# A fused attention and feed-forward kernel: both layer normalizations and half of the square roundings move to ScalarE, and two transposes move one step later in TensorE's order

**Profile.** One profiled execution on the slowest core, in us unless ns is written; L12 is line 12 of the kernel. 1 busy time (PEld: TensorE's weight loads), 2 busy tenths in 40 slices (PEclk: granted clock), 3 DMA queues, 4 the chain that ended last, 5 costly groups with the idle time before them and its releaser, 6 DMA issues.

```text
span 2114.7 us, 51473 instructions
## 1 busy us (share of the span) xinstructions
PE 1832.6 (87%) x15606; PEld 1435.1 (68%) x15606; DVE 1415.0 (67%) x2988; ACT 1007.2 (48%) x2401; POOL 785.4 (37%) x594
## 2 busy tenths in 40 slices
PE   2679888988988998888898889889888988989995
PEld 2347776767766776776776677677767767767765
DVE  3767676667666667766666776766677666667642
ACT  1135455545544554545455554555545554554551
POOL 4123333344343434433334443333344333334312
PEclk9589999999999999999999999999999999999997
DMA  3112222212222211222221222222122222212110
GB/s 102 53 37 73 73 76 69 67 47 71 75 73 71 67 56 61 72 72 77 68 67 45 74 74 72 77 68 68 54 66 72 73 76 69 67 50 68 64 40 13
DMA packets 169074, 138.44 MB, mean 65 GB/s; under 512 B 29673, under 2 KB 160283, under 8 KB 169019
## 3 DMA queue, kind: packets, MB, share of 16 engines
q1 hardware_dynamic: 169040, 138.00, 20.3%
HBM read 22.73 MB, written 10.91 MB: 16 GB/s over the span
## 4 chain that ended last, share of the span: by engine, by line
PE 50%; DVE 21%; issue 15%; ACT 6%; POOL 6%; DVEq 1%; SPq 1%; DMA 0%; POOLq 0%; ACTq 0%
PE bank L1060 26%; PE slot L1011 10%; PE bank L1032 6%; DVE row_max L758 6%; DVE x L775 4%; PE slot L1013 3%; POOL act_T_low L478 3%; ACT probsT L603 2%; PE bank L1052 2%; DVE stats L763 2%; POOL var_eps L471 2%; POOL rstd L473 1%; ACT o_normT_high L571 1%; DVE o_norm L814 1%; ACT relu_T L632 1%
## 5 line engine op out<-in xcount | busy, mean ns | idle before, releaser
L603 ACT ACTIVATE probsT<-slot 128x333 f32<-128x333 f32 (+1 forms) x1536 | 585.5, 446 | 576.7 <-PE slot L1013 576.4
L758 DVE TENSOR_REDUCE row_max<-slot 128x2 f32<-128x666 f32 (+1 forms) x768 | 628.8, 843 | 173.0 <-PE slot L1013 172.7
L1013 PEld LDWEIGHTS slot<-diagonal,ident_bf 128*128 128x128 bf16 (+1 forms) x3072 | 335.7, 109 | 137.6
L1013 PE MATMUL slot<-diagonal,ident_bf 128*128 128x128 bf16 (+1 forms) x3072 | 417.0, 218 | 0.0
L1011 PE MATMUL slot<-k_aug,q_aug 105*128 105x333 bf16 (+1 forms) x1536 | 363.7, 319 | 15.1 <-DVE row_max L758 12.5
L1011 PE MATMUL slot<-q_aug,k_aug 108*128 108x333 bf16 (+1 forms) x1536 | 369.7, 324 | 5.1 <-DVE row_max L758 5.1
L478 POOL TENSOR_TENSOR act_T_low<-relu_T,act_T_high 128x666 fp32r<-128x666 f32 x128 | 206.1, 1610 | 289.9 <-DVE act_T_high L901 289.9
L1032 PE MATMUL bank<-probsT,v_sb 128*32 128x333 f32 (+1 forms) x3072 | 244.3, 450 | 2.2 <-DVE w1T_low L665 2.2
L504 POOL TENSOR_TENSOR qk<-qk,qk_parts 128x666 f32<-128x666 f32 x64 | 93.7, 1465 | 407.6 <-DVE qk_parts L859 407.6
L1060 PE MATMUL bank<-w2T,act_T_high 128*128 128x256 f32 (+1 forms) x768 | 196.4, 293 | 20.6 <-POOL act_T_low L478 19.9
L519 POOL TENSOR_TENSOR x<-x,h_mid 128x768 f32<-128x768 f32 x32 | 58.2, 1819 | 349.9 <-DVE x L823 349.9
(11 more groups left out here) (122 smaller groups left out, 3350.0 us busy)
## 6 DMA issues: line engine op xcount, KB each, us to landing
q_aug<-qk_parts SPq DMA_DIRECT2D x768, 41.6 KB, 2.2
k_aug<-qk_parts SPq DMA_DIRECT2D x768, 41.6 KB, 2.2
v_sb<-v_next SPq DMA_DIRECT2D x32, 768.0 KB, 4.1
h_old<-h_bias SPq DMA_DIRECT2D x32, 384.0 KB, 2.7
imgA<-x_dram SPq DMA_DIRECT2D x32, 256.0 KB, 3.9
out_dram<-x SPq DMA_DIRECT2D x32, 256.0 KB
imgB<-x_dram SPq DMA_DIRECT2D x32, 128.0 KB, 3.6
imgB<-x_dram SPq DMA_DIRECT2D x32, 112.0 KB, 2.8
```

The source lines that it names most:

```text
L603: last = act.activation(probsT[0:rows(t), h % RING, t, :], slot[k][0:rows(t), i, 0:S], ACT.Exp, scale=slope(h))
L758: dve.tensor_reduce(row_max[0:rows(t), (p // 2) % 2, t, 2 * (p % 2):2 * (p % 2) + 2], slot[k][0:rows(t), :, 0:S], AX.X, ALU.max).then_inc( ...
L1013: last = pe.matmul(slot[k][0:rows(t), i, here], ident_bf[0:rows(t), 0:rows(t)], diagonal[0:rows(t), int(what == "exp"), 0:rows(t)], start= ...
```

**Starting point.**

| what | value |
|---|---|
| median of 3 runs (lowest, highest) | 2112.42 us (2111.35, 2112.54) |
| profiled execution | 2116.46 us, its span 2114.7 us |
| TensorE matmul busy | 1832.6 us (87%) |
| VectorE busy | 1415.0 us (67%) |
| ScalarE busy | 1007.2 us (48%) |
| GpSimd busy | 785.4 us (37%) |
| mean granted TensorE clock | 0.949 of full speed |

**Task.**

```python
h = clip(|x[i,j] - x[i+1,j+1]| + |x[i,j+1] - x[i+1,j]|, 0, 1)   # _L0_tok_ref, written out
h = jnp.concatenate([h, txt], axis=1)                        # (32, 333, 256)
h = h + _L0_attn_ref(_layernorm(h, axis=-1), W_qkv, b_qkv, W_out, b_out)
h = h + _L0_ffn_ref(_layernorm(h, axis=-1), fast_b, w_fc, w_proj, u, v, gate)

def _layernorm(x, axis=-1, eps=1e-05):
    m = jnp.mean(x, axis=axis, keepdims=True)
    v = jnp.var(x, axis=axis, keepdims=True)
    return (x - m) / jnp.sqrt(v + eps)
...
h = _bitlinear(x, w_fc) + gate * (x @ v.T @ fast_b.T @ u.T)  # _L0_ffn_ref, hidden 1024
r = jnp.maximum(h, 0.0)
return _bitlinear(r * r, w_proj)
```

**Patch.** The normalizations move from VectorE to ScalarE. There they are `Identity(scale * x + bias)` with scale = rstd and bias = -mean * rstd, so GpSimd makes two more small tiles for each (`neg_mean`, `shift`). ScalarE normalizes to `x2` at the end of step 5 and to `xn` at the end of step 14 (VectorE did so ahead of the general work of step 5 and at the end of step 15). In TensorE's order `otok0` goes to step 6, where `x2t0` was, and `x2t0` and `x2t1` both go to step 7, around `v01`. For square pairs 0 and 4 ScalarE now writes the rounded high part with a second Square, and VectorE's copy is left out; pairs 2 and 6 stay as they were. The square of pair 0 goes from step 9 to step 10. Ahead of the loop the statistics of the first image come before the weights' split on VectorE, and `make_rstd(0, 0)` before the broadcasts on GpSimd.

```diff
@@ -52,8 +52,8 @@
     3: [("qk1", "next"), ("proj0", "prev")],
     4: [("proj1", "prev"), ("qk2", "next")],
     5: [("pv0", "own"), ("mt2", "own")],
-    6: [("x2t0", "prev"), ("qk3", "next")],
-    7: [("x2t1", "prev"), ("v01", "next"), ("otok0", "own")],
+    6: [("otok0", "own"), ("qk3", "next")],
+    7: [("x2t0", "prev"), ("v01", "next"), ("x2t1", "prev")],
     8: [("ffn0", "prev"), ("ffn1", "prev")],
     9: [("pv1", "own"), ("ffn2", "prev"), ("mt3", "own")],
     10: [("otok1", "own"), ("ffn3", "prev"), ("v2", "next")],
...
@@ -67,7 +67,7 @@
            6: ["w1t0"], 7: ["w1t1"], 8: ["w1t2"], 9: ["w1t3"], 11: ["scale2"],
            14: ["w2t0", "w2t1"], 15: ["w2t2", "w2t3"]}
 
-SQUARE_STEPS = {9: 0, 11: 2, 12: 4, 13: 6}
+SQUARE_STEPS = {10: 0, 11: 2, 12: 4, 13: 6}
 
 USES = [use for s in range(STEPS) for use in GENERAL[s] + [(name, "weights") for name in WEIGHTS.get(s, ())]]
 BANKS = 2
...
@@ -468,13 +471,20 @@
             def make_rstd(k, n):
 
                 wait_alone(pool, moments_done[k], n + 1)
-                pool.tensor_scalar(var_eps[:, k, :], moments[:, k, :, 1], EPS, None, ALU.add).then_inc(eps_added[k], 1)
-                pool.wait_ge(eps_added[k], n + 1)
+                pool.tensor_scalar(var_eps[:, k, :], moments[:, k, :, 1], EPS, None, ALU.add)
+                pool.tensor_scalar(neg_mean[:, k, :], moments[:, k, :, 0], -1.0, None, ALU.mult).then_inc(eps_added[k], 1)
+                wait_alone(pool, eps_added[k], n + 1)
                 pool.tensor_tensor(rstd[:, k, :], var_eps[:, k, :], mhalf[:, :], ALU.pow).then_inc(rstd_ready[k], 1)
+                wait_alone(pool, rstd_ready[k], n + 1)
+                pool.tensor_tensor(shift[:, k, :], neg_mean[:, k, :], rstd[:, k, :], ALU.mult).then_inc(
+                    shift_ready[k], 1)
 
             def low_squares(it, m):
 
-                wait_alone(pool, square_high, (it - 1) * 4 + m // 2 + 1)
+                if m % 4 == 0:
+                    wait_alone(pool, squared, (it - 1) * 4 + m // 2 + 1)
+                else:
+                    wait_alone(pool, square_high, (it - 1) * 2 + m // 4 + 1)
                 pool.tensor_tensor(act_T[1][:, m:m + 2, :], relu_T[:, m % 4:m % 4 + 2, :],
                                    act_T[0][:, m:m + 2, :].bitcast(F32), ALU.subtract).then_inc(squares_ready, 1)
...
@@ -547,12 +557,12 @@
             differences(0)
             sum_edges(0)
             image_tokens(0)
+            make_rstd(0, 0)
             pool.wait_ge(qkv_loaded, 16 * 7)
             pool.partition_broadcast(bias_bc[:, :, :].rearrange("p a d -> p (a d)"), bias_row[:, 0:2 * D],
                                      channels=P).then_inc(rows_ready, 1)
             pool.partition_broadcast(gate_bc[:, :], bias_row[:, 2 * D:2 * D + 1], channels=P).then_inc(rows_ready, 1)
             pool.wait_ge(rows_ready, 2)
-            make_rstd(0, 0)
             iterations(pool, body)
 
         @block.scalar
...
@@ -629,7 +639,16 @@
                 step_taken(act, f"ffn{m}", it)
                 step_taken(act, f"ffn{m + 1}", it)
                 two_chunks = relu_T[:, m % 4:m % 4 + 2, :]
+                if m % 4 == 0:
+                    act.activation(act_T[0][:, m:m + 2, :], two_chunks, ACT.Square)
                 act.activation(two_chunks, two_chunks, ACT.Square).then_inc(squared, 1)
+
+            def normalize(k, dst, src, n, ready):
+                wait_alone(act, shift_ready[k], n + 1)
+                for t in range(NT):
+                    last = act.activation(dst[:, t, :], src[:, t, :], ACT.Identity, bias=shift[:, k, t:t + 1],
+                                          scale=rstd[:, k, t:t + 1])
+                last.then_inc(ready, 1)
 
             def body(it):
                 for s in range(STEPS):
...
@@ -642,10 +661,17 @@
                     for name, part in GENERAL[s]:
                         if has(part, it):
                             take_general(name, it)
+                    if s == 5 and has("prev", it):
+
+                        wait_alone(act, stored, it * 32)
+                        normalize(1, x2, h_mid, it - 1, x2_ready)
                     if s == 8 and has("load", it):
                         abs_edges(it + 2)
+                    if s == 14 and has("load", it):
+                        normalize(0, xn, h_new, it + 2, xn_ready)
 
             abs_edges(0)
+            normalize(0, xn, h_new, 0, xn_ready)
             act.wait_ge(bias_scaled, 1)
             iterations(act, body)
...
@@ -766,16 +792,6 @@
                 for t in range(NT):
                     last = dve.bn_aggr(moments[:, k, t, :], stats[:, k, t, :])
                 last.then_inc(moments_done[k], 1)
-
-            def normalize(k, dst, src, n, ready, tiles=range(NT)):
-                if tiles[0] == 0:
-                    wait_alone(dve, rstd_ready[k], n + 1)
-                    wait_alone(dve, moments_done[k], n + 1)
-                for t in tiles:
-                    last = dve.tensor_scalar(dst[:, t, :], src[:, t, :], moments[:, k, t, 0:1],
-                                             rstd[:, k, t:t + 1], ALU.subtract, ALU.mult)
-                if tiles[-1] == NT - 1:
-                    last.then_inc(ready, 1)
 
             def split_maxima(n, g):
...
@@ -873,13 +889,8 @@
                             maxima(*got, t, k, second)
                             if t == NT - 1 and got[1] % 2:
                                 split_maxima(got[0], got[1] // 2)
-                    if s == 5:
-                        if has("next", it):
-                            middle_part(nxt, 0)
-                        if has("prev", it):
-
-                            wait_alone(dve, stored, it * 32)
-                            normalize(1, x2, h_mid, prv, x2_ready)
+                    if s == 5 and has("next", it):
+                        middle_part(nxt, 0)
                     for name, part in GENERAL[s]:
                         if has(part, it):
                             take_general(name, it)
...
@@ -894,7 +905,7 @@
                         if s == 4:
                             step_taken(dve, "proj1", it)
                             layer_norm(1, h_mid, prv)
-                        if s in SQUARE_STEPS:
+                        if SQUARE_STEPS.get(s, 0) % 4 == 2:
 
                             m = SQUARE_STEPS[s]
                             wait_alone(dve, squared, prv * 4 + m // 2 + 1)
...
@@ -905,8 +916,6 @@
                             wait_alone(dve, tokens_ready, it + 3)
                             wait_alone(dve, texts_loaded, (it + 3) * 16)
                             layer_norm(0, h_new, it + 2)
-                        if s == 15:
-                            normalize(0, xn, h_new, it + 2, xn_ready)
                     if isinstance(it, int) and it == -1:
                         ternary_fc(s)
                         if s == 5:
...
@@ -919,13 +928,12 @@
                 step(split(wo, wo_raw, everything))
 
             tables()
+            dve.wait_ge(tokens_ready, 1)
+            dve.wait_ge(texts_loaded, 16)
+            layer_norm(0, h_new, 0)
             dve.wait_ge(qkv_loaded, 16 * 7)
             dve.tensor_tensor(bqk_sb[:, 0:NQ:2], bqk_sb[:, 0:NQ:2], qscale_sb[:, :], ALU.mult).then_inc(bias_scaled, 1)
             step(split(wqkv, wqkv_raw, everything))
-            dve.wait_ge(tokens_ready, 1)
-            dve.wait_ge(texts_loaded, 16)
-            layer_norm(0, h_new, 0)
-            normalize(0, xn, h_new, 0, xn_ready)
             dve.wait_ge(rows_ready, 2)
             iterations(dve, body)
```

More of the change, by code:

```diff
@@ L188, in early_fusion_kernel @@
         rstd = sb("rstd", [P, 2, NT])
+        neg_mean = sb("neg_mean", [P, 2, NT])
+        shift = sb("shift", [P, 2, NT])
         xn = sb("xn", [P, NT, D])
@@ L277, in early_fusion_kernel @@
         rstd_ready = [sem("rstd1_ready"), sem("rstd2_ready")]
+        shift_ready = [sem("shift1_ready"), sem("shift2_ready")]
         xn_ready = sem("xn_ready")
```

**Outcome.** The edit saved 5.9% of the run time.

The kernel after takes 1988.22 us (median of 4 runs, 1985.67 to 1991.73) against 2112.48 us for the kernel before: a ratio of 0.941, 95% interval 0.940 to 0.943, or 124 us saved.

The account below looks back on a forecast made before the run. TensorE was taken to bound the kernel; 1.2 us of gap, about 2 us of clock, VectorE's unnumbered freedom and 0.5 us for xn made about 3.9 us in each of 32 iterations, 125 us: 1988 us, between 1945 and 2050.

Parts of the forecast that it names:

- TensorE's gap of 3.5 us before the first transpose would shrink by 1.2 us a period: Before x2's first transpose: the 3.5 us wait goes, new waits of 1.5 and 0.8 us come, net 1.2 us an iteration.
- the granted clock would give back about 2 us a period: Behind the gap TensorE ran 7 us at clock 0.62, losing 2.7 us; most of it, about 2 us, returns.
- VectorE's earlier freedom would come on top: VectorE, rid of 3.49 us of normalizing three tiles, is free earlier; added to each iteration's gain without its own number.
- the new order would let TensorE work in the gap: While x2 is made, TensorE has otok0, qk3 and part of step 7's scores, so the transposes no longer wait.
- the first normalization would bring 0.5 us a period: TensorE's wait for xn, about 0.5 us in each iteration, was counted as saved.
- the squares would bring nothing: ScalarE's two extra squares lie in stretches where it has idle time; nothing was counted for them.
- 32 iterations would each give 3.9 us, 125 us in all: Whole run: gap, clock, VectorE's freedom and xn's wait together save about 3.9 us in each of 32 iterations, 125 us.

**Why the prediction was right, and where its sum was wrong.**

The kernel was forecast at 1988 us (1945 to 2050) and took 1988.2 us. The main cause of the gain is that VectorE no longer spends 3.5 us in step 5 on the second normalization (after 1.3 us of waiting for `rstd`), with the score maxima and the low part of a transpose queued behind it. With VectorE made to repeat that work in the kernel after, while ScalarE still delivered `x2` at its early time, the kernel took 2069.7 us instead of 1988.2 us: 81.5 us of the 124 us saved. In what follows a period is the time from one image's final addition to the next one's, 61.9 us before and 58.0 us after.

**That TensorE's gap of 3.5 us before the first transpose would shrink by 1.2 us a period: right.** The kernel after has waits of 1.2 us for a score slot, 0.9 us for the second transpose and 0.3 us for the first product, 2.4 us in all, where 1.5 and 0.8 us were forecast, at the places named. The time of `x2` was near as well: 4.7 us after the moments instead of 6.0 us, with GpSimd's added operations shorter than bounded (0.24 and 0.20 us, and the gaps beside them) and ScalarE's three tiles longer (1.59 us for 1.3 us).

**That the granted clock would give back about 2 us a period: right for the whole change, wrong as a gain of its own.** In the 28 steady iterations the clock rose from 0.967 to 1.000, and TensorE's busy time fell by 51 us, 1.8 us a period. But what TensorE loses at the low clock is lost time only where TensorE is what everything waits for. In the kernel before, with the gap filled by idle transposes, the clock was full in the stretches around it the run took 2099.8 us and the period fell from 61.9 to 61.5 us: 0.4 us, since TensorE then waited for VectorE (1.7 us in each of 31 waits ahead of the attention outputs' transposes, 53.6 us for 11.6 us before). With the normalizations off VectorE and the old order kept, the iterations in which the clock fell took 60.6 us and the others 58.6 us, and filling the gap there took 31 us off the run. So the low clock costs 2.0 us in that kernel and 0.4 us in the one it was priced on. The prediction priced the clock by itself, and most of that price is got back only when VectorE is out of the way.

The Trainium skill, "TensorE: Matmul & The Clock Gate", section "HAM oscillation — how this bites in real kernels", reckons the penalty as the throttled time times one half, at 1.2 GHz instead of 2.4. With the normalizations moved alone the granted clock was 0.89 over 16 us, by which the penalty would be 16 x 0.11 = 1.8 us, an estimate from that page's rule, and the measured 2.0 us agree. In the kernel before, this stretch of 16 us, from `h_mid` to the first product, had a clock of 0.79:

```profile
1044.10:1060.10 16.00, 12.34 (x95) 9.45 (x94) 11.17 (x23) 6.51 (x16) 7.61 (x7) 0.79 0.20 67
```

By the same rule it would lose 16 x 0.21 = 3.4 us. It was 1.0 us longer (16.9 us) than the one with the gap filled (15.9 us): there the trace does not bear the rule out as wall time, as another engine was behind.

**That VectorE's earlier freedom would come on top: right, but this is the term whose size was missed.** It was given no number, and the sum leaves 0.2 us for it (3.9 less 1.2, 2 and 0.5). With VectorE made to repeat the normalization the period was 60.6 instead of 58.0 us: 2.6 us, of which 1.7 us also in the iterations at full clock (59.7 us) and the rest through the clock, which fell again in the others. With the new order in both kernels and VectorE about as busy as before, the earlier `x2` and `xn` brought 1.6 us (62.26 to 60.63 us). With the old order and the clock kept full in both kernels the move brought 3.0 us (61.5 to 58.5 us): 0.7 us by `xn`, 1.3 us by `x2` being earlier and 1.0 us by VectorE's shorter queue. The wait of TensorE pointed to the normalization, and the prediction read its length, 3.5 us, as the thing to be shortened. The same 3.5 us stood in VectorE's queue too, and behind it were two maxima (1.6 us), a third, and the low part of the second transpose, on which TensorE's next steps hang.

**That the new order would let TensorE work in the gap: right, but only together with the move.** The order alone left the time where it was (2118.3 us, ratio 1.003, 0.999 to 1.007), as the wait for the normalization turned into one of 3.0 us for a score slot that VectorE had not emptied. On top of the move it brought the run from 2032.8 to 1990.5 us: 0.6 us a period by better cover, the rest by gaps of 1.2 us and less, after which the clock no longer fell.

**That the first normalization would bring 0.5 us a period: right.** From the end of `y1` to the transposes of `xn` it is 1.1 us, and was 1.7 us, with the wait of 0.5 us gone. **That the squares would bring nothing: right.** Without that part the kernel took 1990.5 us.

**That 32 iterations would each give 3.9 us, 125 us in all: right in sum, not in parts.** The steady 28 gave 3.9 us each, 109 us. The last iterations gave 3 us, and the rest came ahead of the first full iterations, which the prediction did not count. The statistics now come before the split of the weights, and TensorE's first transposes start at 22.2 us instead of 31.1 us, its first product at 28.3 us instead of 33.9 us; the first image's end came 15 us earlier, of which about 8 us are the change's and the rest differs from trace to trace. So the agreement to 0.2 us is luck. The runs of the kernel after alone lie between 1985.67 and 1991.73 us, and an iteration count that was too high stood in for a start that was left out.

**What to carry to other kernels.**

When the bottleneck engine waits for an operation on another engine, ask two things: how late the result is, and what else stands in that engine's queue behind the operation. Here, with the new order, the second was worth 2.6 us a period and the first 0.9 us (1.6 us less 0.7 us for `xn`), and an order that gives the waiting engine other work helped only once that other work no longer hung on the same queue. A low granted clock behind a gap is worth its full price (2.0 us here) only if nothing else is late in that stretch, and 0.4 us where something is; filler work in the gap is a cheap way to find out, before the clock is put into a sum.

**What was not expected of the hardware.**

The same operation on VectorE, three tiles of 128x256 float32 from SBUF to SBUF, took 1152 ns a tile for `x2` and 406 ns a tile for `xn`. These two rows are of the kernel before:

```profile
L775 DVE TENSOR_SCALAR x<-h_mid,moments,rstd 128x256 f32<-128x256 f32 x96 | 105.6, 1152 | 41.3 <-POOL rstd L473 39.0 <-issue 2.3
...
L775 DVE TENSOR_SCALAR xn<-h_new,moments,rstd 128x256 f32<-128x256 f32 x96 | 33.6, 406 | 10.9 <-POOL rstd L473 10.9
```

The `x2` tiles run beside three GpSimd operations and end with the last of them:

```profile
1048.44 1.45 POOL L511 TENSOR_TENSOR qk_parts<-qk,qk_parts 128x666 bf16<-128x666 f32 x1
1049.84 1.14 POOL L484 TENSOR_TENSOR edges<-imgA,imgB 128x512 f32<-128x512 f32 x1
1050.94 1.13 POOL L485 TENSOR_TENSOR edges<-imgB,imgA 128x512 f32<-128x512 f32 x1
```

GpSimd's three operations end at 1049.89, 1050.98 and 1052.07 us, and VectorE's three tiles at 1050.03, 1051.13 and 1052.22 us, each about 0.15 us behind one of them; the `xn` tiles run while GpSimd is idle. The last two iterations of the same kernel have no such work left for GpSimd, and there the three `x2` tiles take 1.06 us instead of 3.49 us. One of the two:

```profile
2030.34 1.06 DVE L775 TENSOR_SCALAR x<-h_mid,moments,rstd 128x256 f32<-128x256 f32 x3 [0.65 <-POOL rstd L473]
```

So it is GpSimd's work beside them that holds the tiles up, and 2.4 of the 3.5 us that VectorE's queue lost to the normalization were this. On ScalarE `x2` and `xn` take the same, 591 and 592 ns a tile, the first beside GpSimd's work. The move thus also took the operation away from a contention: slower than VectorE alone by 186 ns a tile, faster than VectorE beside GpSimd by 561 ns. No run moved GpSimd's operations away from that time with the normalization left on VectorE, so what that alone would bring stays open. The Trainium skill, "GPSIMD Engine Reference", section "Specifications", says that GpSimd's SBUF interfaces are shared with VectorE, with contention for instructions in a 2-port mode or with two SBUF inputs. The trace agrees as to the contention; in which mode VectorE's tiles run no row shows.
